# An audio tower kernel on one core: one early sine, split loads for head 0, and two subtractions moved from GpSimd to VectorE

## The edit

- ScalarE computes the sine of one column of ones as soon as they are set, into a tile that nothing reads.
- The 8 transfers of head 0 are split: SyncE's queue starts the two `k_op` transfers of set 0. ScalarE's queue starts the other six, set 1 first, after the casts of batch 0. Each waits there for the pieces of its own set alone.
- The two subtractions of set 0 in batch 0 run on VectorE, behind the clip. Those of set 1, and all of later batches, stay on GpSimd.

The other heads are loaded as before.

```diff
--- before.py
+++ after.py
@@ -178,6 +178,7 @@
         w_pad_t = sb("w_pad_t", [P, P])
         hid = [sb(f"hid{i}", [P, 4 * P]) for i in range(4)]
 
+        warm = sb("warm", [P, 1])
         s_ones = sem("s_ones")
         s_w = sem("s_w"); s_w2 = sem("s_w2"); s_rpow = sem("s_rpow")
         s_late = sem("s_late")
@@ -234,6 +235,19 @@
 
             return bank[SIDE if b < B - 1 else ATTEND]
 
+        def load_k(i, s, eng):
+            for t in range(2):
+                r = TILE * (2 * s + t)
+                eng.dma_start(k_op[i % NOP][r:r + KSIDE, :, :].rearrange("r c t -> r (c t)"),
+                              k_dram[s, :, i, t * DH * L // 2:(t + 1) * DH * L // 2].rearrange(
+                                  "p (e n) -> p e n", e=2)).then_inc(op_in[i % NOP], 16)
+
+        def load_q(i, s, eng):
+            for t in range(2):
+                r = TILE * (2 * s + t)
+                eng.dma_start(q_op[i % NOP][r + KSIDE:r + KSIDE + NPIECE, :, :, :].rearrange("r e c t -> r (e c t)"),
+                              q_dram[s, :, i, t * DH * L // 2:(t + 1) * DH * L // 2]).then_inc(op_in[i % NOP], 16)
+
         nW = [0, 0, 0]
         block = ctx.enter_context(nc.Block())
 
@@ -272,6 +286,9 @@
                              piece[s][p][:, 1, :]).then_inc(piece_out[s][p], 16)
 
             def load_operands(i):
+                if i == 0:
+                    load_k(0, 0, sp)
+                    return
                 j = i % NOP
                 if i >= NOP:
                     for c in CHUNKS:
@@ -457,9 +474,8 @@
                 fold(num_f, num8, L).then_inc(num_f_done, 1)
 
             layer_scale("in", 0)
-            for s in (1, 0):
-                first_left(0, s)
-                third_piece(0, s)
+            first_left(0, 1)
+            third_piece(0, 1)
             for u in range(-4, 2):
                 side(u)
             for i in range(NHEAD):
@@ -496,6 +512,9 @@
             load(w_qk_sb[:, :], w_qk, s_w2, 1)
             load(w_v_sb[:, :], w_v, s_w2, 1)
 
+
+            act.wait_ge(s_ones, 1)
+            nc.scalar.activation(warm[:, :], ones[:, 0:1], ACT.Sin)
             act.wait_ge(consts_set, 8)
             act.wait_ge(s_rpow, 4)
 
@@ -642,6 +661,14 @@
             second_piece(0, 1)
             first_piece(0, 0)
             second_piece(0, 0)
+            act.wait_ge(op_mask, 16 * 4 * NOP)
+            act.wait_ge(op_one, NOP)
+            for s in (1, 0):
+                for p in range(NPIECE):
+                    act.wait_ge(piece_out[s][p], 32)
+                if s == 1:
+                    load_k(0, 1, act)
+                load_q(0, s, act)
 
             def first_den(u):
 
@@ -965,6 +992,12 @@
                 aggregate("in", 0, u)
             reduce_args(0)
             clip_args(0)
+            dve.wait_ge(piece_made[0][0], 1)
+            nc.vector.tensor_tensor(left[0][:, :, :], arg[0][:, :, :], piece[0][0][:, :, :], ALU.subtract).then_inc(left_made[0], 1)
+            dve.wait_ge(left_made[0], 1)
+            dve.wait_ge(piece_made[0][1], 1)
+            nc.vector.tensor_tensor(piece[0][2][:, :, :], left[0][:, :, :], piece[0][1][:, :, :],
+                                    ALU.subtract).then_inc(piece_made[0][2], 1)
 
             def times_num(u, c, before, scale=1.0):
```

## What the kernel has to compute

```python
h = _L0_tok_ref(x, weight, bias)                    # convolution, 9 taps
h = h + _L0_attn_ref(_layernorm(h), w_qkv, w_proj, b_proj, paramR)
h = h + _L0_ffn_ref(...)                            # one expert for each batch
h = h + _L1_attn_ref(...)                           # softmax attention
h = h + _L1_ffn_ref(...)                            # 2 of 8 experts

def _L0_attn_ref(x, w_qkv, w_proj, b_proj, paramR):
    q, k, v = ...                                   # 8 heads of 16 dimensions
    diff = q[:, :, :, None, :] - k[:, :, None, :, :]
    near0 = jnp.abs(diff) < 1e-08
    safe = jnp.where(near0, 1.0, diff)
    s = jnp.where(near0, R, jnp.sin(R * safe) / safe)
    a4 = jnp.prod(s, axis=-1) ** 4
    attn = a4 / (jnp.sum(a4, axis=-1, keepdims=True) + 1e-06)
    ...
```

## Where the time went without the edit

| what | value |
|---|---|
| time, median of 3 runs | 1417.67 us |
| time of the profiled execution | 1416.53 us |
| span of the profiled execution | 1414.8 us |
| granted TensorE clock, mean | 0.997 |
| busy, whole span | TensorE 1090.6 us, VectorE 1110.4 us, ScalarE 1110.4 us, GpSimd 1095.8 us |
| busy in 0 to 40 us of the span | TensorE 18.07 us, VectorE 2.75 us, ScalarE 8.00 us, GpSimd 14.34 us |
| busy in 90 to 500 us (410 us) | TensorE 303.28 us, VectorE 370.54 us, ScalarE 372.76 us, GpSimd 386.70 us |
| busy in 500 to 1000 us (500 us) | TensorE 367.14 us, VectorE 450.93 us, ScalarE 453.72 us, GpSimd 469.05 us |
| function table loads on ScalarE | 15: one ahead of the first copy, one ahead of the first sine, 13 around the exponentials |

### Its profile

How to read it: one execution, slowest core, us unless ns; L and a number is a source line. 1 busy time by engine, 2 the same in 40 slices (tenths; PEclk the granted TensorE clock), 3 DMA queues, 4 the chain that set the end, 5 groups by cost and what they waited for, 6 DMA issues and landing times.

```text
span 1414.8 us, 17375 instructions
## 1 busy us (share of the span) xinstructions
PE 1090.6 (77%) x4820; PEld 519.6 (37%) x4820; DVE 1110.4 (78%) x1432; ACT 1110.4 (78%) x1691; POOL 1095.8 (77%) x864
## 2 busy tenths in 40 slices
PE   5577776777777777767776778677777899999998
PEld 3022322322232223223332323222222566666676
DVE  0799899889988998899889989998988365664343
ACT  2699898899889988998898899899888565653333
POOL 4399999999999999999999999999889655542000
PEclk9999999999999999999999999999999999999999
DMA  3300000000000000000000000000000000000000
GB/s 72 103 11 29 12 6 25 13 9 8 22 16 9 6 26 13 10 11 21 12 6 18 17 8 9 18 16 8 6 3 3 0 2 3 1 1 2 8 9 16
DMA packets 29078, 20.80 MB, mean 15 GB/s; under 512 B 6572, under 2 KB 25622, under 8 KB 28982
## 3 DMA queue, kind: packets, MB, share of 16 engines
q1 hardware_dynamic: 28406, 19.43, 5.0%
q10 hardware_dynamic: 576, 0.26, 0.1%
HBM read 12.33 MB, written 7.34 MB: 14 GB/s over the span
## 4 chain that ended last, share of the span: by engine, by line
PE 35%; POOL 25%; ACT 17%; issue 14%; DVE 8%; SPq 1%; DMA 0%; POOLq 0%; DVEq 0%; ACTq 0%
PE pair L1348 7%; POOL eight L424 7%; ACT pair L663 5%; POOL eight L451 5%; PE pair L1507 4%; PE pair L1495 4%; DVE den L981 4%; POOL head L424 4%; ACT den L650 3%; POOL eight L455 3%; DVE num L974 3%; PE pair L1190 3%; PE pair L1320 2%; PE pair L1360 2%; PE pair L1442 2%
## 5 line engine op out<-in xcount | busy, mean ns | idle before, releaser
L1348 PE MATMUL pair<-q_op,k_op 10*128 10x512 bf16 x2048 | 561.7, 604 | 275.8 <-DVE den L981 114.9
L981 DVE SCALAR_TENSOR_TENSOR den<-pair,den 128x1024 f32<-128x1024 f32 x384 | 456.8, 1216 | 62.0 <-PE pair L1348 59.5
L974 DVE SCALAR_TENSOR_TENSOR num<-pair,num 128x1024 f32<-128x1024 f32 x384 | 454.0, 1214 | 48.3 <-ACT pair L663 44.0
L663 ACT ACTIVATE pair<-pair 128x1024 f32<-128x1024 f32 x384 | 384.7, 1013 | 32.8 <-PE pair L1348 30.2
L1348 PEld LDWEIGHTS pair<-q_op,k_op 10*128 10x128 bf16 x2048 | 102.4, 100 | 661.3 <-DVE den L981 256.3
L424 POOL TENSOR_TENSOR eight<-den 128x1024 f32<-128x1024 f32 x64 | 151.0, 2359 | 47.2 <-DVE den L981 47.1
L650 ACT ACTIVATE den<-pair 128x1024 f32<-128x1024 f32 x128 | 130.2, 1017 | 60.2 <-PE pair L1348 59.6
L424 POOL TENSOR_TENSOR head<-eight 128x512 f32<-128x512 f32 x128 | 163.8, 1280 | 10.0
L451 POOL TENSOR_TENSOR eight<-eight 128x1024 f32<-128x1024 f32 x64 | 153.9, 2405 | 4.2 <-ACT eight L669 4.2
L424 POOL TENSOR_TENSOR eight<-num 128x1024 f32<-128x1024 f32 x64 | 151.2, 2363 | 1.0 <-DVE num L974 1.0
L455 POOL TENSOR_TENSOR eight<-eight 128x1024 f32<-128x1024 f32 x64 | 150.9, 2357 | 0.0
(11 more groups left out here) (207 smaller groups left out, 1499.7 us busy)
## 6 DMA issues: line engine op xcount, KB each, us to landing
k_op<-k_pieces SPq DMA_DIRECT2D x256, 12.0 KB
q_op<-q_pieces SPq DMA_DIRECT2D x256, 12.0 KB
q_pieces<-piece SPq DMA_DIRECT2D x48, 64.0 KB, 1.5
k_pieces<-piece SPq DMA_DIRECT2D x48, 64.0 KB, 1.6
xs<-in_x SPq DMA_DIRECT2D x16, 64.0 KB, 2.3
w_sb<-in_w SPq DMA_DIRECT2D x1, 1024.0 KB
out<-h SPq DMA_DIRECT2D x4, 256.0 KB, 2.3
q_op<-in_q_rows SPq DMA_DIRECT2D x16, 40.0 KB
```

The source lines that it names most:

```text
L663: nc.scalar.activation(a[:, :], a[:, :], ACT.Sin).then_inc(act_done[c], 1)
L974: nc.vector.scalar_tensor_tensor(n, pair[PAIR[c]][:, :], scale, n, ALU.mult, ALU.mult).then_inc(taken[c], 1)
L981: nc.vector.scalar_tensor_tensor(d, pair[PAIR[c]][:, :], 1.0, d, ALU.mult, ALU.mult).then_inc(taken[c], 1)
L1348: mm = nc.tensor.matmul(a[:, t * 512:(t + 1) * 512], k_op[j][r:r + ROWS, lane, par * P:(par + 1) * P], q_op[j][r:r + ROWS, :, lane, :], st ...
```

## Expected

It took the prologue as steps waiting on each other, no engine full, with GpSimd 94% busy behind it. Terms of -1.3, -0.75 and -3.1 us gave -5.1 us, from 1417.67 to 1412.6 us; 8 in 10 between 1410.0 and 1415.4 us.

## Measured

Change in run time: -0.29%.

The changed kernel takes 1412.96 us (median of 12 runs, 1410.11 to 1413.89). The kernel before, timed in the same rounds, takes 1416.9 us (12 runs, 1414.06 to 1419.27). The ratio is 0.9971, with a 95% interval of 0.9964 to 0.9979: faster by 4.1 us, with 3.0 to 5.1 us as bounds (the two medians differ by 3.9 us).

A forecast was written before the change was run, and what follows sets the result against it.

The forecast's parts named there:

- The table load ahead of the first copy: Prologue, ScalarE: the early sine moves the 1.28 us load to a time when ScalarE is idle, -1.3 us.
- The second table load: ScalarE, at 41.48 us: it goes too, but the next sine's fill waits for VectorE's multiply, so nothing is counted.
- The subtractions on VectorE: Prologue, batch 0: both end about 1.3 us earlier, but SyncE's store issues hold back the last store, -0.75 us.
- The split of the transfers: Prologue, head 0: two queues put the first fill 4.9 to 5.2 us after the last store's start, -3.1 us.
- That the whole gain reaches the end: Behind the prologue: engines keep their order, GpSimd is 94% busy, so the prologue's saving shifts everything after it, once.
- way to the other side: ScalarE's six issues and the waiting copy cost more, the new phase loses against GpSimd's folds: about 1421 us; slower 0.04.

## Review

### Why the prediction was right

The prediction put the kernel at 1412.6 us, 5.1 us less than before, by three terms in the prologue, all of which would reach the end. It was measured at 1412.96 us, 3.9 us less than the 1416.9 us of the kernel before in the same rounds. The direction, the mechanism in the main and the range (1410.0 to 1415.4 us) held. Each term was somewhat too large, the chain that sets the new start of the pipeline was another than the one named, and one thing in the pipeline wasn't foreseen.

**The main cause** is that the first head's eight operand transfers no longer stand in one queue behind the last store. With only this part taken back, the first difference matmul (the first fill) comes at 38.17 us instead of 35.31 to 35.42 us, and the kernel takes 1415.81 us instead of 1412.96 us. That is about 2.8 of the 4.5 us by which the first fill moved. How much of it is the second queue, and how much the start of half the transfers ahead of the last store, wasn't separated.

**The table load ahead of the first copy, forecast at -1.3 us.** Right, and nearly so in size. The load of 1.28 us went to 2.61 us, where ScalarE was idle. The first copy moved from 15.29 and 15.44 us to 14.07 and 14.35 us. With only the early sine taken back, the first fill came 1.0 to 1.1 us later, and the mean time was 1.2 us longer (1413.67 instead of 1412.45 us).

**The second table load, forecast at 0.** Right. With it and without it, VectorE's first multiply into the numerator starts 5.34 and 5.35 us after the first fill: the sine that follows waits for a fill that waits for VectorE.

**The subtractions on VectorE, forecast at -0.75 us.** The mechanism was right and the size was not. VectorE ended the last third piece early (at 29.08 us instead of 31.29 us, 1.2 us of it from the table load). The last four stores in SyncE's queue then stood one behind the other, 0.47 us apart, and held the last one. It came 0.5 us earlier, counted from the start of the q and k projection. In the finished kernel part of that is hidden, as ScalarE's queue has a chain of its own that doesn't wait for these pieces until its last two transfers. With only the subtractions put back on GpSimd, the first fill came at 35.70 us, and the time was 1412.44 us, not told from 1412.96 us.

**The split of the transfers, forecast at -3.1 us.** The first fill was to come 4.9 to 5.2 us after the start of the last store. It came 5.46 us and 5.09 us after it in two traces of the same kernel, against 8.13 and 8.04 us before: 2.6 to 3.0 us. The forecast followed the wrong chain. It said that only two issues would be left behind the landing of the last store. The steps that it names (1.7 us to that landing, 0.44 us for each issue, 1.8 us for the landing) come to 4.4 us at most, and the 4.9 to 5.2 us hold a rest that it doesn't explain. What the first fill waits for is the landing of set 1's last store, then six issues on ScalarE. The four of set 1 last from 29.79 to 32.61 us, so the two of set 0 start 2.77 us after the start of the last store (32.73 less 29.96) and not 1.7 us. The first issue on ScalarE alone takes 1.29 us, against 0.83 us for the first on SyncE before. The landing was longer as well: from the start of the last issue of a `q_op` transfer it is 1.69 to 1.78 us in the three traces where SyncE issued alone, and 1.81, 2.06 and 2.17 us in three where both queues issued. That this term came so near is in part luck: the unexplained rest came near to the issues that it left out. SyncE's chain ends within some 0.3 us of ScalarE's.

**That the whole gain reaches the end.** Largely right. In a second trace of the changed kernel the last fill of the first attention came 4.2 and 4.4 us earlier than in the two traces of the kernel before. In the first trace it was only 1.8 us earlier. The 2.2 us were lost in one instruction: the clip of batch 1 on VectorE took 2.62 us instead of 0.41 us, because GpSimd's multiply, which starts within 0.01 us of it, got ahead. The same unchanged kernel showed both in two traces. The prediction had no term for it. Its way to the other side, a new phase against GpSimd's folds that costs several us, names the two engines, but the phase is not what changed: the two starts are as close in the kernel before.

The measured 3.9 us are less than the 4.5 us at the first fill. Part of the scatter is TensorE's clock: the kernel before takes 1417.34 us (median) where the mean granted clock of the execution is 0.997 or 0.998, and 1414.16 us where it is 1.000. Compared at equal clock, and without the executions of the changed kernel that lie 2 us above the others, the change is worth about 4.0 us. What stays open is how often the clip is long in each kernel, and where the last few tenths between 4.0 and 4.2 to 4.4 us went. The interval of the measurement (3.0 to 5.1 us) takes in all of these.

### What to carry to other kernels

A prologue in which each step waits for the one before is worth shortening even where the loop behind it is full on all engines, as all that follows shifts with it (here 4.2 to 4.4 of 4.5 us reached the last fill in a trace without the long clip). Count each queue as a chain of its own, from the first thing that it waits for through every issue to the landing; when transfers are split over two queues, the longer of the two chains is what is left, and a further part that shortens only the other is worth little.

Two traces that differ by a few us in 1400 have to be compared at marks along the way (first fill, one instruction of each head, last fill) and not by their spans. Here the spans differed by the right amount for the wrong reason. Where the times lie in groups, a median over some 10 executions can hide a difference of 1 us or make one up, so compare the groups, or the means.

### What the runs showed of the hardware

- Two instructions of VectorE and GpSimd that start within 0.01 us of each other may be served in either order. Here they are a clip of 0.41 us and a multiply of 2.34 us. In one order the multiply takes 0.29 us longer, in the other the clip 2.2 us. By the records the clip starts no earlier than the multiply in any of the eight traces (two of each kernel, one of each of four variants), and in five of them it was still served first. The same unchanged kernel differs by 2.3 us at its last fill, nearly all of it for this.
- Where the pipeline ends and TensorE is less busy (2.00 of 5 us in the stretch 1115 to 1120 us before), its granted clock fell to 0.50, 1.2 GHz, in seven of the eight traces and not at all in one. From the matmul with which TensorE resumes to the end, the trace without a fall took 293.4 us, the three with about 3.4 us at 0.50 took 294.8 to 295.1 us, and the four with about 6.8 us at 0.50 took 296.0 to 296.7 us. Executions of the kernel before have mean clocks of 0.997, 0.999 and 1.000, which fit the three cases. What decides which one comes wasn't tried.
- A small transfer (12 KB) that is issued while the other queue also issues landed later. For `q_op` transfers it took 1.81 to 2.17 us from the start of the issue to the landing, against 1.69 to 1.78 us. Two `k_op` transfers took 2.32 and 2.40 us, but their issue is some 0.3 us longer by itself (0.7 to 0.8 us against 0.44 us). The two traces of one kernel differ by 0.36 us in this alone (2.17 and 1.81 us). The cause is open.
